# One graph layer: edge rows scattered into three tables, 25 equal node chunks, and sums of up to four tiles in shared columns

## The chip, the cores and the metric

The kernel runs on one core of a Trainium2 chip. Its time is the device time of one launch in microseconds, taken as the median of several runs. The engines are TensorE (PE), VectorE (DVE), ScalarE (ACT), GpSimd (POOL) and SyncE (SP); each works through its own list of instructions in order and waits on semaphores for the others. DMAs are issued from the lists of SP, ACT and POOL and run beside them.

## What is computed

12500 nodes have 128 features each (`x`), and 400000 edges carry a source, a target and a distance. The edges are sorted by target. An edge beyond the cutoff of 10 contributes nothing; with these inputs 71145 edges are near enough.

```python
width = CUTOFF / NUM_RBF * 0.5                      # CUTOFF 10.0, NUM_RBF 50
centers = jnp.linspace(0.0, CUTOFF, NUM_RBF)
rbf = jnp.exp(-(distances[:, None] - centers) ** 2 / (2.0 * width * width))
cut = 0.5 * (jnp.cos(jnp.pi * distances / CUTOFF) + 1.0) * (distances <= CUTOFF)
W = (silu(rbf @ fw1 + fb1) @ fw2 + fb2) * cut[:, None]
messages = (x[src] @ pw + pb) * W
agg = jax.ops.segment_sum(messages, dst, num_segments=num_atoms)
out = _layernorm(x + (x + (silu(agg @ mw1 + mb1) @ mw2 + mb2)))
```

## The kernel before

All arithmetic is float32. The edges are cut into 640 rows of 625, and 128 rows are a row group; there are five. DVE compacts a group: `drop_far` marks edges beyond the cutoff and counts them, ten calls of `shift_by` move the kept edges to the row's front by powers of two (a mask and up to three predicated copies each, L994 to L998), and `pair_up` writes distance and packed ids side by side (L1003, L1004). The rows go to DRAM (`pair_rows`, L385 and L584). The kept edges of all rows, end to end, are the stream from which tiles of 128 edges are cut. To find where a tile begins, PE sums the counts (L769), DVE copies the row ends (`take_ends`), counts those that lie ahead of a tile (`find_rows`), and POOL fetches four row ends by an indirect DMA (`quad`, L561). From these DVE works out three addresses per tile, POOL gathers three pieces (L569), and DVE selects from them (`select_pieces`). The results are the tables of the group: distance, source, target and cutoff weight of every tile, a tile per partition.

There are 564 tiles. Four tiles are a macro (141 macros), four macros a unit (36). The five groups begin at tiles 0, 96, 208, 320 and 436.

At the start, PE and ACT project `x` to `proj_rows` in 25 chunks of 512 nodes (L634, L639, L652; SP stores them, L433), while DVE prepares group 0. ACT then clears the sums `agg` (L664). The loop follows. For each unit SP loads its distances into `dist_bc`, each half broadcast over 64 partitions (L406), and ACT makes the radial functions (L671, L674). For each macro POOL gathers four tiles of 128 projected rows from DRAM by indirect DMAs (L575), into one of four slots, so POOL waits until the message of the macro four before is done. PE's order for macro m is first layer of m+1 (L789), second layer of m (L795, L798), sums of m-1 (L807). ACT applies silu (L679). DVE multiplies PE's result with the gathered rows (message, L1177). To sum messages by target, DVE makes for each tile a 128 x 64 matrix `member` that has the cutoff weight where the edge's target is the n-th after the tile's smallest (L1171); PE multiplies message by member into 64 columns of PSUM, and DVE adds these to `agg` at a column read from a table (`add_tile`, L1193).

The order is written out by hand. DVE's iteration m holds message m, one step of the next group's preparation (`prepare(k, n)`, from three macros after a group starts, one n per macro), node work that is due, then four times an add of macro m-1 and a member of macro m+1. PE, POOL and SP have their own `prepare` with the same counting. Preparing SP's part and the distance loads share SP's list: `store_ends`, `store_rows` and `store_dist` stand ahead of the load of a unit.

A node chunk has 512 nodes (the last 212). Once all edges that can reach it are added (`NODE_AFTER`), PE applies the two node layers (L820, L826, L829), ACT silu (L686), DVE adds twice `x` (`residual`, L1201) and takes statistics (L1207, L1210) and inverse roots (L1215 to L1225), ACT normalises (L695), SP stores. The work of the last three chunks stands behind the loop. If the data break the limits that the tables rely on, a flag (`bad`) sends the kernel into a second, general path behind the loop.

```python
            def add_tile(m, t, start):
                if t == 0:
                    dve.wait_ge(main.summed, m + 1)
                dve.wait_ge(main.added, MACRO * m + t + 1)
                V.tensor_tensor(agg[:, bass.ds(start, WINDOW)], agg[:, bass.ds(start, WINDOW)],
                                ps_sum[m % 2][:, WINDOW * t:WINDOW * (t + 1)], ALU.add).then_inc(main.added, 1)
```

## Time and profile before

| | |
|---|---|
| median of 3 runs | 1004.96 us (1001.94, 1004.96, 1005.08) |
| the profiled execution | 1002.36 us |
| its span on the core | 1000.6 us |
| mean granted TensorE clock in it | 0.794 of full speed |
| busy | PE 64%, DVE 58%, POOL 57%, ACT 36% |
| gathers of the loop (L575) | 564, 967 ns each |

The page of a profile gives the busy time of each engine, the idle time ahead of each group of instructions and what ended it (the releaser), and the chain of waits that ended last, followed back from the end. "Remote" stands for a releaser that the trace doesn't name. "Issue" is time in which an engine waited for nothing that the profile shows. PE's starts are recorded, its ends are modelled. A name with a q behind (SPq, POOLq, DVEq) is the list of instructions of that engine, where DMAs, counters and waits stand. Idle time of an engine that nobody waits for costs nothing.

### The profile page before, as it was taken

The page shows a single profiled execution, that of the slowest core. Times are in us where ns is not written, and L with a number is a line of the kernel's source. Part 1 is how long each engine was busy: PE and PEld are TensorE (multiplying, and loading weights), DVE is VectorE, ACT ScalarE, POOL GpSimd, SP SyncE. Part 2 cuts the span into 40 slices and gives each one's busy share as a digit, 9 for nine tenths or more (in the row PEclk, how much of TensorE's full clock was granted, in tenths as well). Part 3 has the DMA queues.
Part 4 walks back from the last instruction along what each step waited for, and adds up shares of the span by engine and source line. Part 5 has one row for each costly group of instructions (what it writes and reads, how often), then busy time and mean ns, then how long its engine had stood idle before and what let it go on. Part 6 is the DMA issues. An engine that isn't in the chain of part 4 may idle for free.

```text
span 1000.6 us, 12094 instructions
## 1 busy us (share of the span) xinstructions
PE 641.2 (64%) x3572; PEld 546.6 (55%) x3572; DVE 576.2 (58%) x2138; ACT 356.0 (36%) x486; POOL 574.7 (57%) x639
## 2 busy tenths in 40 slices
PE   6945665656755576585647557485737668786574
PEld 5835554645645465474536556374626567665363
DVE  5766853656954554686537359762834444454347
ACT  5983122222232233232421414052333433353253
POOL 4156656666657556756565665566646655665540
PEclk9967777787777777687858888777778887887798
DMA  8951524321315322131424313133421442251112
GB/s 267 331 145 52 159 62 116 89 63 45 84 40 144 85 61 63 45 77 40 136 79 133 86 43 79 38 109 102 105 56 40 107 122 64 59 158 45 46 55 73
DMA packets 56911, 92.65 MB, mean 93 GB/s; under 512 B 12996, under 2 KB 32260, under 8 KB 56840
## 3 DMA queue, kind: packets, MB, share of 16 engines
q1 hardware_dynamic: 37576, 52.14, 17.8%
q0 software_dynamic: 19168, 39.68, 16.1%
q8 instruction: 30, 0.49, 0.2%
q14 instruction: 41, 0.34, 0.1%
q10 hardware_dynamic: 96, 0.00, 0.0%
HBM read 75.40 MB, written 16.37 MB: 92 GB/s over the span
## 4 chain that ended last, share of the span: by engine, by line
another core or an unknown queue 24%; DVE 22%; PE 18%; issue 16%; ACT 15%; DMA 2%; DVEq 1%; SPq 0%; ACTq 0%
PE ps_w L798 5%; PE ps_sum L807 5%; DVE agg L1193 5%; PE ps_h L789 4%; DVE message L1177 4%; ACT act_t L679 2%; ACT L674 2%; ACT L679 2%; ACT square L671 2%; DVE near_dist L998 2%; ACT rbf L674 2%; DVE member L1171 2%; DVE near_ids L998 2%; ACT x_ring L695 2%
## 5 line engine op out<-in xcount | busy, mean ns | idle before, releaser
L575 POOL DMA_INDIRECT gathered<-proj_rows,src_tab x564 | 545.4, 967 | 327.0 <-DVE message L1177 164.6
L807 PE MATMUL ps_sum<-member,message 128*128 128x64 f32 x1128 | 183.2, 317 | 103.5 <-DVE message L1177 83.0
L1177 DVE TENSOR_TENSOR message<-ps_w,gathered 128x512 f32<-128x512 f32 x141 | 97.4, 691 | 261.5 <-remote 126.7
L807 PEld LDWEIGHTS ps_sum<-member,message 128*128 128x128 f32 x1128 | 175.8, 237 | 111.9 <-DVE message L1177 89.7
L679 ACT ACTIVATE act_t<-ps_h 128x512 f32<-128x512 f32 x141 | 81.4, 595 | 420.0 <-remote 271.1
L798 PEld LDWEIGHTS ps_w<-fw_sb,act_t 128*128 128x128 f32 x1128 | 189.0, 237 | 18.5 <-issue 3.9
L795 PE MATMUL ps_w<-bias_rhs,one_lanes 128*128 128x512 bf16 x141 | 65.2, 463 | 205.4 <-ACT act_t L679 152.2
L798 PE MATMUL ps_w<-fw_sb,act_t 128*128 128x128 f32 x1128 | 187.1, 321 | 0.0
L1193 DVE TENSOR_TENSOR agg<-agg,ps_sum 128x64 f32 x564 | 122.2, 217 | 110.5 <-remote 71.1
L789 PE MATMUL ps_h<-rbf,fw_halves 128*128 128x256 f32 x564 | 176.2, 440 | 12.8 <-issue 8.9
L1171 DVE TENSOR_SCALAR member<-iota_f,dst_tab,cut_tab 128x64 f32<-128x64 f32 x564 | 178.0, 326 | 0.9 <-issue 0.5
L795 PEld LDWEIGHTS ps_w<-bias_rhs,one_lanes 128*128 128x128 bf16 x141 | 14.7, 105 | 237.9 <-ACT act_t L679 171.9
L789 PEld LDWEIGHTS ps_h<-rbf,fw_halves 128*128 128x128 f32 x564 | 114.4, 221 | 39.2 <-issue 28.1
L686 ACT ACTIVATE node_act<-ps_node,mb_col 128x512 f32<-128x512 f32 (+1 forms) x24 | 16.2, 677 | 199.5 <-remote 86.9
L679 ACT ACT_TABLE_LOAD x36 | 46.2, 1283 | 0.6
L674 ACT ACT_TABLE_LOAD x35 | 44.9, 1283 | 0.6
L671 ACT ACTIVATE square<-dist_bc,rbf_shift,rbf_scale 128x1024 f32<-128x1024 f32 x36 | 44.4, 1232 | 0.0
L695 ACT ACTIVATE x_ring<-x_ring,shift,rstd 128x128 f32<-128x128 f32 x96 | 39.1, 484 | 4.6 <-DVEq L1225 4.6
L674 ACT ACTIVATE rbf<-square 128x1024 f32<-128x1024 f32 x36 | 38.0, 1057 | 0.4
L998 DVE COPY_PREDICATED near_dist<-moves_now,near_dist 128x624 f32<-128x624 int16 (+9 forms) x50 | 37.3, 746 | 0.2
L998 DVE COPY_PREDICATED near_ids<-moves_now,near_ids 128x624 int32<-128x624 int16 (+9 forms) x50 | 37.2, 745 | 0.0
L996 DVE COPY_PREDICATED move<-moves_now,move 128x624 int16<-128x624 int16 (+8 forms) x45 | 34.3, 763 | 1.5
(154 smaller groups left out, 489.4 us busy)
## 6 DMA issues: line engine op xcount, KB each, us to landing
dist_bc<-tile_dist SPq DMA_DIRECT2D x70, 256.0 KB
x_ring<-in_x SPq DMA_DIRECT2D x48, 256.0 KB, 4.5
gathered<-proj_rows,src_tab POOLq DMA_INDIRECT x564
proj_rows<-x_ring SPq DMA_DIRECT2D x24, 256.0 KB, 3.5
out_nodes<-x_ring SPq DMA_DIRECT2D x24, 256.0 KB
pair_rows<-pairs SPq DMA_DIRECT2D x4, 640.0 KB
near_dist<-in_edge_weight SPq DMA_DIRECT2D x5, 312.5 KB
src_in<-in_src SPq DMA_DIRECT2D x5, 312.5 KB
```

The lines of the kernel that those rows point to most:

```text
L575: nc.gpsimd.indirect_dma_start(out=gathered[:, slot, :], out_offset=None, in_=proj, in_offset=bass.IndirectOffsetOnAxis(ap=table[:, c:c + ...
L671: nc.scalar.activation(square[:, :], dist_bc[:, parity, :, :], ACT.Square, bias=rbf_shift[:, 0:1], scale=rbf_scale[:, 0:1]).then_inc(p.squ ...
L674: nc.scalar.activation(rbf[:, parity, :, :], square[:, :], ACT.Exp, scale=-1.0 / (2.0 * WIDTH * WIDTH)).then_inc(p.rbf_ready, 1)
L679: nc.scalar.activation(act_t[:, parity, :], ps_h[parity][:, :], ACT.Silu).then_inc(p.act_ready, 1)
L789: last = nc.tensor.matmul(ps_h[n % 2][:, 256 * half:256 * half + 256], fw1_halves[:, half, :], rbf[:, parity, n % MACRO, :], start=True, s ...
L795: nc.tensor.matmul(ps_w[n % 2][:, :], one_lanes[:, 0:P], bias_rhs[:, FB2, :, :], start=True, stop=False, skip_group_check=True)
L798: last = nc.tensor.matmul(ps_w[n % 2][:, t * P:(t + 1) * P], act_t[:, n % 2, t * P:(t + 1) * P], fw2_sb[:, :], start=False, stop=True, ski ...
L807: last = nc.tensor.matmul(ps_sum[m % 2][:, WINDOW * t:WINDOW * (t + 1)], message[:, m % 2, t * P:(t + 1) * P], member[:, m % 2, t, :], sta ...
L998: step(V.copy_predicated(kept[:, 0:keep], moves_now[:, s:EDGE_COLS], kept[:, s:EDGE_COLS]))
L1171: V.tensor_scalar(member[:, m % 2, t, :], iota_f[:, 0:WINDOW], dst_tab[k % 2][:, c:c + 1], cut_tab[k % 2][:, c:c + 1], ALU.is_equal, ALU.mult)
L1177: V.tensor_tensor(message[:, n % 2, :], ps_w[n % 2][:, :], gathered[:, MACRO * slot:MACRO * (slot + 1), :].rearrange("p t f -> p (t f)"), ...
L1193: V.tensor_tensor(agg[:, bass.ds(start, WINDOW)], agg[:, bass.ds(start, WINDOW)], ps_sum[m % 2][:, WINDOW * t:WINDOW * (t + 1)], ALU.add). ...
```

## The change

**Rows.** The row groups have 509, 660, 660, 660 and 636 columns. After compaction only the first 144 (group 0) or 192 columns are kept; those past a row's count are marked as far and empty. PE adds the counts to the start of each row in the stream (`sum_starts`, three small matmuls), and one indirect DMA on POOL (`scatter_rows`) writes all 128 rows of a group to three tables in DRAM, row r to table r mod 3, at the row's place in the stream. So in each table the slots between are empty, and the rows that overlap a row's padding lie in another table. The tables are emptied ahead, the first 128 tiles by POOL at the start, the rest by SP behind the loads of unit 2. Pieces are then plain loads of a tile's 128 slots from each table (SP, L424; POOL for group 0), and DVE joins them by a minimum of the distances and an OR of the ids. `row_ends`, quads, indirect piece gathers and addresses of tiles are gone. The step numbers N_ of preparation move by one or two, and SP's `prepare` runs one macro earlier. Copies within a shift step no longer signal a semaphore. The groups begin at tiles 0, 88, 200, 316 and 436.

**Sums.** Tiles 0 to 159 share 64 columns by four, tiles 160 to 303 by two, the rest have their own. PE accumulates the tiles that share in PSUM, and DVE adds once for them: 40 macros with one add, 36 with two, 65 with four. Targets are counted from the smallest of the leading tile, by extra matmuls on the tables (`turn_targets`).

**Chunks.** All 25 node chunks have 500 nodes, 125 rows of four; loads of x in the loop and stores (but the last three) are one transfer of 125 rows. The projection keeps its slices of 512 nodes. Behind the loop stand chunk 24 and the second half of chunk 23.

**Start and loads.** SP loads x first, then the edges of group 0; the edges of group 1 come behind the projection's stores, and `store_dist(0)` by SP behind those. Weights come by POOL's queue. ACT first clears `dist_bc` (a new instruction), whose loads now fill 51 partitions per half. The radial functions of the last unit are made for its one macro.

```diff
-EDGE_COLS = 625
+ROW_COLS = (509, 660, 660, 660, 636)
+KEPT = (144, 192, 192, 192, 192)
+THIRDS = 3
-GROUP_STARTS = (0, 96, 208, 320, 436, TILES)
+GROUP_STARTS = (0, 88, 200, 316, 436, TILES)
+SHARED = ((160, 4), (304, 2), (TILES, 1))
...
-                    sp.dma_start(dist_bc[64 * half:64 * half + 64, parity, 0:macros, :],
-                                 v.rearrange("m t s -> m (t s)").partition_broadcast(64)).then_inc(loaded[parity], 16)
+                    sp.dma_start(dist_bc[64 * half:64 * half + RBF + 1, parity, 0:macros, :],
+                                 v.rearrange("m t s -> m (t s)").partition_broadcast(RBF + 1))\
...
+            def load_pieces(k):
+                sp.wait_ge(rows_stored, 16 * (k + 1))
+                for c in range(THIRDS):
+                    sp.dma_start(pieces[c][:, :, :].rearrange("p s c -> p (s c)"),
+                                 table_part(c, GROUP_STARTS[k], P)).then_inc(pieces_loaded, 16)
...
-            def gather_quad(k):
-            def gather_pieces(k):
+            def scatter_rows(g):
+                pool.wait_ge(addressed, g + 1)
+                pool.wait_ge(compacted, g + 1)
                 nc.gpsimd.indirect_dma_start(
+                    out=slot_tables, out_offset=bass.IndirectOffsetOnAxis(ap=address_i[:, 0:1], axis=0),
+                    in_=pairs[:, 0:KEPT[g], :].rearrange("p s c -> p (s c)"), in_offset=None).then_inc(rows_stored, 16)
...
                 for t in range(MACRO):
-                    last = nc.tensor.matmul(ps_sum[m % 2][:, WINDOW * t:WINDOW * (t + 1)],
+                    at = WINDOW * (t // n)
+                    last = nc.tensor.matmul(ps_sum[m % 2][:, at:at + WINDOW],
                                             message[:, m % 2, t * P:(t + 1) * P], member[:, m % 2, t, :],
-                                            start=True, stop=True)
+                                            start=(t % n == 0), stop=(t % n == n - 1))
...
+                keep = min(cols - s, KEPT[g]) if s >= 256 else cols - s
...
+            def select_ids(k):
+                done(V.scalar_tensor_tensor(out=row_ids[:, :], in0=pieces[0][:, :, 1], scalar=0, in1=pieces[1][:, :, 1],
+                                            op0=ALU.logical_shift_left, op1=ALU.bitwise_or))
...
+                done(V.tensor_tensor(row_dist[:, :], pieces_f[0][:, :, 0], pieces_f[1][:, :, 0], ALU.min))
...
-            residual(ENDING)
             for t in range(MACRO):
                 add_tile(m, t, starts[t])
-            statistics(ENDING)
-            residual(CHUNKS - 2)
-            statistics(CHUNKS - 2)
-            roots(ENDING, 2)
-            residual(CHUNKS - 1)
-            statistics(CHUNKS - 1)
-            roots(CHUNKS - 1, 1)
+            residual(LAST - 1)
+            statistics(LAST - 1)
+            roots(LAST - 2, 2)
+            residual(LAST)
+            statistics(LAST)
+            roots(LAST, 1)
```

POOL's list before, from the start's last pieces into the loop, in runs of equal instructions; `gathered` is a tile's 128 projected rows, `quad` and `piece` serve the preparation:

```order
L569 DMA piece<-pair_rows,address_i 128x256 x3
L588 DMA tile_dist<-row_dist 96x128
L575 DMA gathered<-proj_rows,src_tab 128x128 x28
L561 DMA quad<-row_ends,row_at_i 128x4
L575 DMA gathered<-proj_rows,src_tab 128x128 x32
L569 DMA piece<-pair_rows,address_i 128x256 x3
L575 DMA gathered<-proj_rows,src_tab 128x128 x64
```

and the same place after the change; `slot_tables` are the three tables:

```order
L604 DMA slot_tables<-pairs,address_i 217344x2
L617 DMA piece<-slot_tables 128x256 x3
L609 DMA gathered<-proj_rows,src_tab 128x128 x60
L604 DMA slot_tables<-pairs,address_i 217344x2
L609 DMA gathered<-proj_rows,src_tab 128x128 x88
```

Between two groups' gathers stands one scatter, where a quad and three pieces stood.

DVE's list before, one early iteration of the loop with a shift step (`moves_now`, `move`, `near_dist`, `near_ids`) and a step of `find_rows`:

```order
L1177 TENSOR_TENSOR message<-ps_w,gathered 128x512
L994 TENSOR_SCALAR moves_now<-move 128x625
L996 COPY_PREDICATED move<-moves_now,move 128x617
L998 COPY_PREDICATED near_dist<-moves_now,near_dist 128x617
L998 COPY_PREDICATED near_ids<-moves_now,near_ids 128x617
L1021 TENSOR_SCALAR ended<-ends,first 128x256
L1022 TENSOR_REDUCE row_at<-ended 128x1
L1025 CAST row_at_i<-row_at 128x1
L1193 ISA
L1193 TENSOR_TENSOR agg<-agg,ps_sum 128x64
L1171 TENSOR_SCALAR member<-iota_f,dst_tab,cut_tab 128x64
L1193 ISA
```

and after, the iteration with the same kind of step:

```order
L1242 TENSOR_TENSOR message<-ps_w,gathered 128x512
L1070 TENSOR_SCALAR moves_now<-move 128x660
L1072 COPY_PREDICATED move<-moves_now,move 128x652
L1073 COPY_PREDICATED near_dist<-moves_now,near_dist 128x652
L1074 COPY_PREDICATED near_ids<-moves_now,near_ids 128x652
L1258 ISA
L1258 TENSOR_TENSOR agg<-agg,ps_sum 128x64
L1236 TENSOR_SCALAR member<-iota_f,dst_tab,cut_tab 128x64 x4
```

Before, the add and the member stand four times in turn; now one add is followed by four members, and the shift acts on more columns.

## Rows read from the trace of the kernel before

**Rows 1.** The page: span, busy time by engine, and the chain that ended last.

```profile
span 1000.6 us, 12094 instructions
...
PE 641.2 (64%) x3572; PEld 546.6 (55%) x3572; DVE 576.2 (58%) x2138; ACT 356.0 (36%) x486; POOL 574.7 (57%) x639
...
another core or an unknown queue 24%; DVE 22%; PE 18%; issue 16%; ACT 15%; DMA 2%; DVEq 1%; SPq 0%; ACTq 0%
```

**Rows 2.** Timeline of start and loop's ends: start us, us, instruction [idle before <-releaser].

```profile
7.17 1.28 ACT L639 ACT_TABLE_LOAD   x1 [7.17 <-PE ps_w L742]
...
54.12 0.29 DVE L1061 TENSOR_SCALAR from_next<-iota_f,splits 128x128 int32<-128x128 f32 x1 [8.80 <-DMA piece<-pair_rows,address_i]
...
55.23 11.24 ACT L664 ACTIVATE agg<-ones_cols 128x2560 f32<-128x2560 f32 x5 [1.41 <-issue]
...
70.97 0.98 DVE L1171 TENSOR_SCALAR member<-iota_f,dst_tab,cut_tab 128x64 f32<-128x64 f32 x4 [0.15 <-DVE counts L985]
...
75.75 0.69 DVE L1177 TENSOR_TENSOR message<-ps_w,gathered 128x512 f32<-128x512 f32 x1 [3.80 <-PE ps_w L798]
...
984.08 0.68 DVE L1177 TENSOR_TENSOR message<-ps_w,gathered 128x512 f32<-128x512 f32 x1
```

**Rows 3.** The page's costliest groups: line, instruction, count | busy us, mean ns | idle before, releaser.

```profile
L575 POOL DMA_INDIRECT gathered<-proj_rows,src_tab x564 | 545.4, 967 | 327.0 <-DVE message L1177 164.6
...
L1177 DVE TENSOR_TENSOR message<-ps_w,gathered 128x512 f32<-128x512 f32 x141 | 97.4, 691 | 261.5 <-remote 126.7
...
L679 ACT ACTIVATE act_t<-ps_h 128x512 f32<-128x512 f32 x141 | 81.4, 595 | 420.0 <-remote 271.1
...
L1193 DVE TENSOR_TENSOR agg<-agg,ps_sum 128x64 f32 x564 | 122.2, 217 | 110.5 <-remote 71.1
```

**Rows 4.** Waits of POOL: us in total, times, longest.

```profile
POOL gathered L575 <- DVE message L1177: 164.6, 53, 11.1
POOL gathered L575 <- issue: 159.3, 510, 1.7
...
POOL quad L561 <- DVEq L1026: 15.8, 4, 4.4
```

**Rows 5.** Timeline of 306 to 335 us, on PE, DVE, ACT and POOL.

```profile
309.85 1.05 PE L798 MATMUL ps_w<-fw_sb,act_t 128*128 128x128 f32 x8
...
322.98 0.69 DVE L1177 TENSOR_TENSOR message<-ps_w,gathered 128x512 f32<-128x512 f32 x1 [10.23 <-remote]
...
332.17 1.09 ACT L679 ACTIVATE act_t<-ps_h 128x512 f32<-128x512 f32 x2 [17.75 <-remote]
...
332.21 0.22 DVE L1193 TENSOR_TENSOR agg<-agg,ps_sum 128x64 f32 x1 [8.53 <-remote]
...
332.57 0.21 DVE L1193 TENSOR_TENSOR agg<-agg,ps_sum 128x64 f32 x1
...
334.74 0.94 POOL L575 DMA_INDIRECT gathered<-proj_rows,src_tab  x1 [6.09 <-DVE message L1177]
```

**Rows 6.** Single lines: duration ns min/median/max, first and last start, forms.

```profile
L569 POOL DMA_INDIRECT piece<-pair_rows,address_i x15: 940/946/1002, 47.6 to 677.0; - x15
...
L561 POOL DMA_INDIRECT quad<-row_ends,row_at_i x5: 939/945/1573, 19.9 to 621.1; - x5
...
L998 DVE COPY_PREDICATED near_dist<-moves_now,near_dist x50: 290/834/881, 9.9 to 658.0; 128x624 f32<-128x624 int16 x5, 128x623 f32<-128x623 int16 x5, 128x621 f32<-128x621 int16 x5, 128x617 f32<-128x617 int16 x5
```

**Rows 7.** SP's longest wait, first distance loads, and the queue's packets, 57 to 75 us.

```profile
SPq L385 <- DVEq L1005: 183.5, 4, 49.7
...
58.50 2.00 SPq L406 DMA_DIRECT2D dist_bc<-tile_dist  x3
...
q1 hardware_dynamic: 1632, 1.57, 39.0%
```

**Rows 8.** Timeline of DVE behind the last adds.

```profile
987.25 0.86 DVE L1207 BATCH_NORM_STATS2 stats<-x_ring 128x6 f32<-128x128 f32 x4
988.15 0.38 DVE L1210 BATCH_NORM_AGGREGATE mean_var<-stats 128x2 f32<-128x6 f32 x4
```

More of the change, by code:

```diff
@@ L50, in group_of, with sharing @@
     return k, MACRO * m - GROUP_STARTS[k]
+SHARED = ((160, 4), (304, 2), (TILES, 1))
+def sharing(m):
+    return next(tiles for end, tiles in SHARED if MACRO * m < end)
+ADDED_BY = [0]
+for _m in range(MACROS):
+    ADDED_BY.append(ADDED_BY[-1] + MACRO // sharing(_m))
 ALL_TILES = EDGES // P
@@ L211, in build @@
-        row_start = sb("row_start", [P, 1])
-        address = sb("address", [P, 3])
-        address_i = sb("address_i", [P, 3], I32)
-        left = sb("left", [P, 1])
-        held = sb("held", [P, 1])
+        address_i = sb("address_i", [P, 1], I32)
+        near_count = sb("near_count", [P, 1])
         worse = sb("worse", [P, 1])
         bad = sb("bad", [P, 1])
-        pieces = [sb(f"piece{i}", [P, P, 2], I32) for i in range(3)]
-        piece_f = pieces[0].bitcast(F32)
-        from_next = [sb(f"from_next{i}", [P, P], I32) for i in range(2)]
+        pieces = [sb(f"piece{i}", [P, P, 2], I32) for i in range(THIRDS)]
@@ L222, in build @@
+        pieces_f = [piece.bitcast(F32) for piece in pieces]
+        row_ids = sb("row_ids", [P, P], I32)
         row_dist = sb("row_dist", [P, P])
@@ L437, in _ @@
[L437 to L438 removed]
+            for i in range(SLICES):
+                sp.wait_ge(proj_copied, i + 1)
+                for lo, hi in in_parts(slice_rows(i)):
+                    sp.dma_start(slice_of(proj, i)[lo:hi, :], ring_of(i, lo, hi)).then_inc(proj_stored[i % RING], 16)
+                if 2 <= i and i - 2 + RING < SLICES:
+                    sp.wait_ge(proj_stored[(i - 2) % RING], 16 * slice_transfers(i - 2))
+                    load_x(i - 2 + RING)
@@ L487, in _ @@
                 nodes(m)
-            for i in range(ENDING, CHUNKS):
+            for i in range(LAST - 2, CHUNKS):
                 store_out(i)
@@ L1002, in pair_up @@
                 settle()
-                step(V.tensor_scalar(pairs[:, :, 1], near_ids[:, :], 0, None, ALU.bitwise_or))
-                done(V.tensor_copy(pairs_f[:, :, 0], near_dist[:, g % 2, :]))
+                V.scalar_tensor_tensor(out=pairs[:, 0:n, 1], in0=within[:, 0:n], scalar=0, in1=near_ids[:, 0:n],
+                                       op0=ALU.logical_shift_left, op1=ALU.bitwise_and)
+                done(V.tensor_tensor(pairs_f[:, 0:n, 0], near_dist[:, g % 2, 0:n], behind[:, 0:n], ALU.max))
```

635 lines of the change are left out of this document (318 added, 317 removed).

## The prediction, made before the changed kernel was run

> **What bounds the kernel now.** Read the page's first lines first [rows 1]: in 1000.6 us no engine is full. PE is busy 64%, DVE 58%, POOL 57%, ACT 36%. The chain of waits that ended last [rows 1] has no owner either: 24% lies at "another core or an unknown queue", 22% on DVE, 18% on PE, 16% at issue. So the kernel is bound by waiting between engines, and the next view to read is who waits.
>
> The loop of 141 macros takes most of the span. Its first message comes at 75.75 us and its last at 984.08 [rows 2], which is 908.3 us / 140 = 6.49 us a macro. The floor that POOL alone sets is lower: a gather takes 0.967 us [rows 3] and is followed by 0.30 us of issue [rows 4], 1.27 us, times four = 5.1 us a macro. POOL's waits [rows 4] show what fills the gap: 164.6 us, in 53 waits, until a message of DVE has freed one of the four slots that POOL may run ahead.
>
> Why are messages late while POOL runs? The stretch from 306 to 335 us shows it [rows 5]. POOL issues gathers back to back up to 328.65 (334.74 less 6.09 of idle). PE's second layer stands there at 309.85, modelled to end at 310.90, yet the message that needs it starts at 322.98 after 10.23 us of idle DVE. ACT starts its next activations at 332.17, after 17.75 us of idle. By then POOL has stopped (it waits for a message) and everything moves at once: two activations and, at 332.21, the adds. In other words, PE's results reach the others late while POOL's gathers run, and the backlog of macros is worked off in a burst when POOL stops. The totals fit: ACT act_t waits 271.1 us on something "remote", DVE message 126.7, DVE agg 71.1 [rows 3]. I don't know why; I use it as the trace shows it. A macro's time is then POOL's own run (5.1 us) plus a share of the burst, in which PE, ACT and DVE set the pace.
>
> **The change part by part.**
>
> *Indirect DMAs on POOL.* Each group had one quad and three pieces through POOL, now one scatter; the pieces come by plain DMAs from SP. Four of the five groups do so inside the loop: 16 indirect DMAs go, 4 come. A piece costs 0.946 us [rows 6] plus 0.30 of issue, 1.25; 16 x 1.25 = 20.0 us out. A scatter of 128 rows isn't in the trace. The nearest rows are the piece (128 rows of 1 KB, 0.95) and the slowest quad (1.57) [rows 6]; I take the piece, 4 x 1.25 = 5.0, at most 4 x 1.9 = 7.6. Net -15.0 us of POOL's run. The quads also made POOL wait 15.8 us for DVE [rows 4]. Since such a stop lets the backlog drain, I count it at nothing, and -15.8 as the far bound; the near bound of the whole term is 0, if each saved microsecond returns as a wait for a message. I take -15.0, because POOL's run is what the messages are held back behind [rows 5].
>
> *Waits added there.* On POOL the scatter waits for DVE's pairs and address; the gathers of that macro stand behind it, and behind them the messages. It stands five macros after DVE's step in numbering, and POOL may run only four ahead, so the wait is about the rest of one DVE iteration, under 3 us by the copies of rows 6, four times. On SP the piece loads wait for the scatter, and the distance loads and x and out transfers stand behind them. SP already blocked up to 49.7 us for the compaction at the same place [rows 7], so I count 0, with +12 (4 x 3) in the range.
>
> *Adds on DVE.* Adds fall from 564 to 40 + 72 + 260 = 372, so 192 go. An add takes 217 ns busy [rows 3], but the adds and members overlap: adds of one macro start 0.36 us apart with a member between (332.21, 332.57) [rows 5], and four members alone take 0.98, 0.245 each [rows 2]. One add less frees 0.115 us, 192 x 0.115 = 22 us of DVE. Most of DVE's time lies beside POOL's run. By DVE's 22% of the chain [rows 1] it is worth 0.22 x 22 = -4.9 us; bounds 0 and -22. Where DVE is no longer late, PE's sums of the tiles are next, and their number stays.
>
> *Preparation on DVE.* Out: selecting the pieces, finding rows, pairs of 640 columns, all on [128 x 128] to [128 x 640] tiles. In: two marks, pairs of 192 columns, four combinings and a few checks. The shifts act on 660 columns for 625 and are cut to 192 in the last steps. At 0.88 us for 624 columns, the longest, against 0.29 for 113, the shortest (1.15 ns a column) [rows 6], 35 columns on three copies in eight steps add 35 x 1.15 ns x 24 = 1.0 us a group, about what the shorter last steps and pairs give back. I count 0, with -8 to +8 us of DVE, 2 us of time by the same 22%.
>
> *Start.* Before, DVE waited 8.80 us for the pieces, which came at 54.12 [rows 2]. With 509 columns for 625, nine shift steps for ten and one scatter in place of a store and three gathers, the pieces come some 10 us earlier (27 copies and 9 masks at 116 x 1.15 ns less, one step of some 2.8 us less, and two thirds of the 8.80), so this leaves the path. The path that stays is ACT's: projection, 11.24 us of clearing the sums from 55.23, then radial, first layer and the first message at 75.75 [rows 2]. The clearing of the distance buffer is new on ACT (2048 columns, where five clears of 2560 take 11.24 us: 1.8 us) and stands before the projection, where ACT idled 7.17 us [rows 2]; x comes earlier and hides it. What isn't hidden: the distances are now stored by SP after the projection table is complete, behind 1 MB of edge loads, and only then loaded in broadcast. The first loads were issued at 58.50 [rows 7]. I expect them at 59 to 61, and take +2 us for the first message, from -2 (x and with it the projection earlier) to +10 (below).
>
> *Distance loads.* They fetch 51 partitions, not 64: 72 loads of 204 packets of 1 KB for 256, a fifth less. At the start the queue moved 1632 packets in 18 us at 39.0% of 16 engines [rows 7], 0.39 x 16 x 18 / 1632 = 69 ns each. Over all 16 engines a unit (408 packets) takes 408 x 69 ns / 16 = 1.8 us, hidden behind some eight macros of lead: 0.
>
> The Trainium skill, DMA: Bandwidth & Descriptors, section "Why a DMA increments its semaphore by 16 and not by 1", speaks against this: a DMA of SP uses the largest number of engines up to 16 that divides the slowest dimension, so 64 partitions use 16 engines and 51 would use 3; the same rule makes the 125-row x and out transfers use 5. The sum would then be that of the slower rival below. No row here has 51 partitions.
>
> *Tail.* Before, DVE worked after the last adds on the statistics of chunk 22, residual and statistics of 23, their roots, then 24 [rows 8]. Now chunk 22's statistics (0.86 + 0.38) lie in the loop: -1.2 us. Chunk 24 has 500 nodes, not 212; its matmuls and activation lie beside DVE's roots of the chunks ahead. Its store grows from 53 to 125 rows, at most +1. I count -1.
>
> Sum: -15.0 - 4.9 + 2 - 1 = -18.9 us. The profiled execution took 1002.4 us (span 1000.6 and 1.8 around it); 1002.4 - 18.9 = 983.5. The three runs shown lie on both sides of that execution (1001.94, 1004.96, 1005.08), so I add nothing: **983 us**. The own range of this case is 965 to 998.
>
> **The rivals.**
>
> *Nothing arrives.* The burst, not POOL's run, sets the macro: POOL waits 164.6 us for messages [rows 4], and 15 us less run only lengthen these waits. For it: no engine is full. Against it: at 306 to 328 the run itself holds the messages back. Price: both loop terms are lost, start and tail stay: 1002.4 + 2 - 1 = 1003, 997 to 1007.
>
> *Slower, by narrow loads.* If the distance loads of 51 rows go over few engines, say three, a unit takes 408 x 69 ns / 3 = 9.4 us for 1.8. At the start that lies open: 2 us + 7.6 = +10 before the first message, and again in part for unit 1. In the loop 36 such loads share their engines with the gathers, and a gather's rows on these engines land late. Against it: gathers and loads run several macros ahead. The loop gains 19.9 us; with +10 at the start and -1 at the tail 10.9 remain, so it decides from 10.9 / 36 = 0.3 us a unit. At 0.8 us a unit (each of its 16 gathers held up by 50 ns, less than one packet of 69): 1002.4 - 19.9 + 10 - 1 + 29 = 1020; range 1004 to 1030.
>
> *Much faster.* POOL loses its stops and DVE its adds, and the bursts become shorter. If half of the 164.6 us of waits goes too: 983 - 82 = 901, and a quarter gives 942. For it: DVE and POOL lie in one loop through the slots. Against it: PE's late results are not touched by any edit. Range 900 to 960.
>
> That the change does not do what it says, that is, that the general path runs, is excluded: the counts of rows and groups in these inputs stay within the new limits, so only the fast path runs.
>
> **How the numbers follow.** Chances: forecast 0.50, nothing arrives 0.20, slower by narrow loads 0.15, much faster 0.15. About 0.3% (3 us) is what a measurement of this kernel tells from no change, so "same" is 1002 to 1008. Faster: 0.50 + 0.15 + two fifths of the second case (0.08) = 0.73. Same: the rest of that case, 0.12. Slower: 0.15. The range leaves out the lower half of the much faster case (0.08) and most of the slower one (0.12): 942 to 1008.
>
> **What would show it.** POOL's indirect DMAs outside gathers fall from 20 to 5, at about 1 us each; the loop from first to last message falls from 908 to about 888 us; waits of gathers for messages stay near 165. L1193's successor counts 372 adds. The first message lies at 74 to 80; if it is past 83, or the distance loads land over 6 us after issue, the narrow loads are real. The tail from last message to end stays near 15.5 us. It would be wrong if the sum of POOL's waits grew by what its run lost, or if waits on the piece loads or the scatter appear among DVE's longest.

## The result and the profile after

The changed kernel takes 955.22 us (median of 9 runs, 950.31 to 964.35); the kernel before took 1004.71 in the same rounds (10 runs). The ratio, taken from the fast executions alone, is 0.9517 with a 95% interval of 0.948 to 0.9553. That is 49 us less, where the forecast of 983 was 22 less. The direction was right, and less than half of the size was forecast. The 955 lie below the range that the forecast gave as its own case (965 to 998) and within that of its rival "much faster" (900 to 960).

The page of the changed kernel, with the lines that answer to [rows 1] and [rows 3] (line, instruction, count | busy us, mean ns | idle before, releaser):

```profile
span 946.3 us, 11714 instructions
...
PE 633.5 (67%) x3609; PEld 544.2 (58%) x3609; DVE 532.1 (56%) x1900; ACT 357.5 (38%) x487; POOL 573.1 (61%) x636
...
another core or an unknown queue 26%; DVE 26%; PE 22%; issue 14%; ACT 8%; DMA 2%; DVEq 2%; SPq 0%; POOL 0%; POOLq 0%
...
L609 POOL DMA_INDIRECT gathered<-proj_rows,src_tab x564 | 552.7, 980 | 321.2 <-issue 164.2
L1242 DVE TENSOR_TENSOR message<-ps_w,gathered 128x512 f32<-128x512 f32 x141 | 97.1, 689 | 282.3 <-remote 178.1
...
L716 ACT ACTIVATE act_t<-ps_h 128x512 f32<-128x512 f32 x141 | 82.5, 595 | 341.9 <-remote 179.4
...
L1258 DVE TENSOR_TENSOR agg<-agg,ps_sum 128x64 f32 x372 | 80.6, 217 | 90.8 <-remote 64.9
```

The adds are 372, as counted. The picture is the old one: no engine is full, and ACT and DVE still wait for results of PE with "remote" as the releaser. For `act_t` these waits of ACT fell from 271.1 to 179.4 us. DVE's for messages rose from 126.7 to 178.1, and ACT's for the node layers rose too, before and after:

```profile
ACT node_act L686 <- remote: 86.9, 7, 20.9
```

```profile
ACT node_act L722 <- remote: 135.6, 13, 17.0
```

With the adds (71.1 and 64.9), the waits put down to "remote" sum to 555.8 us before and 558.0 after. So, as far as one execution of each shows, the change moved these waits and did not lower them.

The timeline, at the places of [rows 2]:

```profile
52.63 11.24 ACT L701 ACTIVATE agg<-ones_cols 128x2560 f32<-128x2560 f32 x5 [1.41 <-issue]
67.41 1.24 ACT L708 ACTIVATE square<-dist_bc,rbf_shift,rbf_scale 128x1024 f32<-128x1024 f32 x1 [3.54 <-DMA dist_bc<-tile_dist]
...
53.87 0.99 POOL L609 DMA_INDIRECT gathered<-proj_rows,src_tab  x1 [12.96 <-SPq L470]
...
76.57 0.69 DVE L1242 TENSOR_TENSOR message<-ps_w,gathered 128x512 f32<-128x512 f32 x1 [11.68 <-PE ps_w L855]
...
929.82 0.68 DVE L1242 TENSOR_TENSOR message<-ps_w,gathered 128x512 f32<-128x512 f32 x1
```

The first message comes 0.8 us later than before, and the tail from the last message is as long (946.3 - 929.8 = 16.5, before 1000.6 - 984.1 = 16.5). The whole gain lies in the loop: 853.2 us from the first to the last message, 908.3 before. The two profiled executions lie 54.3 us apart, 5 more than the medians: the one of the changed kernel is the fastest of its executions.

POOL's list tells where. First its two ends, in the line of the gathers before and after (duration ns min/median/max, first and last start):

```profile
L575 POOL DMA_INDIRECT gathered<-proj_rows,src_tab x564: 938/944/1852, 60.0 to 969.5; - x188
```

```profile
L609 POOL DMA_INDIRECT gathered<-proj_rows,src_tab x564: 946/952/1931, 53.9 to 919.1; - x188
```

The gathers begin 6.1 us earlier, their stream is 44.3 us shorter (909.5 to 865.2), and the last message follows the last gather 3.9 us sooner (14.6 to 10.7). POOL's waits (total us, times, longest), before, where [rows 4] has the others, and after:

```profile
POOL piece L569 <- issue: 9.9, 13, 3.4
POOL piece L569 <- DMA pair_rows<-pairs: 6.7, 2, 5.8
```

```profile
POOL gathered L609 <- issue: 164.2, 514, 4.4
POOL gathered L609 <- DVE message L1242: 144.0, 49, 7.3
...
POOL slot_tables L604 <- issue: 1.2, 4, 0.3
```

and the scatter's line:

```profile
L604 POOL DMA_INDIRECT slot_tables<-pairs,address_i x5: 1004/1007/1059, 34.0 to 627.7; - x5
```

| POOL's stream of gathers, us | before | after | difference |
|---|---|---|---|
| gathers, busy | 545.4 | 552.7 | +7.3 |
| gathers, issue | 159.3 | 164.2 | +4.9 |
| waits for messages | 164.6 | 144.0 | -20.6 |
| quads and pieces, then scatters, busy (16 x 0.945, 4 x 1.007) | 15.1 | 4.0 | -11.1 |
| idle ahead of pieces, then scatters (issue 9.3, a DMA 0.9) | 10.2 | 1.2 | -9.0 |
| waits at the quads for DVE | 15.8 | 0 | -15.8 |

Of the pieces' waits, 0.6 us of issue and the 5.8 stand ahead of the loop and aren't in the table. It sums to -44.3, the whole difference. The indirect DMAs that left take 20.1 us net, with the idle time ahead of the pieces (I had said 15.0). The other 24 us net are waits of POOL, 36.4 less, and gathers a little slower. I had left those waits as they were but for 5 us. The table rests on one execution of each kernel; in the changed kernel's repeat below, the waits for messages are 148.2.

### The profile page after: what moved, and what is told of

Same layout as the page of the kernel before. It is cut to its first block, busy times and chain, and to the rows that moved or that the text cites. A ratio compares the mean times of both kernels' runs of the same rounds, so it can differ in the third digit from the quotient of the medians.

```text
span 946.3 us, 11714 instructions
## 1 busy us (share of the span) xinstructions
PE 633.5 (67%) x3609; PEld 544.2 (58%) x3609; DVE 532.1 (56%) x1900; ACT 357.5 (38%) x487; POOL 573.1 (61%) x636
## 4 chain that ended last, share of the span: by engine, by line
another core or an unknown queue 26%; DVE 26%; PE 22%; issue 14%; ACT 8%; DMA 2%; DVEq 2%; SPq 0%; POOL 0%; POOLq 0%
PE ps_sum L866 6%; PE ps_w L855 6%; PE ps_h L846 5%; DVE message L1242 4%; DVE agg L1258 3%; DVE member L1236 3%; DVE near_dist L1073 2%; DVE near_ids L1074 2%; ACT act_t L716 2%; PE ps_w L852 2%; DVE move L1072 1%; DVE stats L1271 1%; ACT L716 1%; ACT L711 1%
## 5 line engine op out<-in xcount | busy, mean ns | idle before, releaser
L609 POOL DMA_INDIRECT gathered<-proj_rows,src_tab x564 | 552.7, 980 | 321.2 <-issue 164.2
L1242 DVE TENSOR_TENSOR message<-ps_w,gathered 128x512 f32<-128x512 f32 x141 | 97.1, 689 | 282.3 <-remote 178.1
L716 ACT ACTIVATE act_t<-ps_h 128x512 f32<-128x512 f32 x141 | 82.5, 595 | 341.9 <-remote 179.4
L855 PEld LDWEIGHTS ps_w<-fw_sb,act_t 128*128 128x128 f32 x1128 | 185.0, 233 | 22.2 <-issue 7.4
L855 PE MATMUL ps_w<-fw_sb,act_t 128*128 128x128 f32 x1128 | 184.6, 317 | 2.1 <-issue 1.7
L1236 DVE TENSOR_SCALAR member<-iota_f,dst_tab,cut_tab 128x64 f32<-128x64 f32 x564 | 162.3, 331 | 1.4 <-issue 0.7
L1258 DVE TENSOR_TENSOR agg<-agg,ps_sum 128x64 f32 x372 | 80.6, 217 | 90.8 <-remote 64.9
L722 ACT ACTIVATE node_act<-ps_node,mb_col 128x500 f32<-128x500 f32 x24 | 16.2, 677 | 216.2 <-remote 135.6
L708 ACT ACTIVATE square<-dist_bc,rbf_shift,rbf_scale 128x1024 f32<-128x1024 f32 (+1 forms) x36 | 43.8, 1215 | 7.4 <-DMA dist_bc<-tile_dist 5.1
L730 ACT ACTIVATE x_ring<-x_ring,shift,rstd 125x128 f32<-125x128 f32 x96 | 39.2, 483 | 1.6 <-DVEq L1290 1.6
L711 ACT ACTIVATE rbf<-square 128x1024 f32<-128x1024 f32 (+1 forms) x36 | 37.4, 1039 | 0.4
L1073 DVE COPY_PREDICATED near_dist<-moves_now,near_dist 128x628 f32<-128x628 int16 (+25 forms) x49 | 36.1, 736 | 0.2
L1074 DVE COPY_PREDICATED near_ids<-moves_now,near_ids 128x628 int32<-128x628 int16 (+25 forms) x49 | 35.7, 728 | 0.0
L1072 DVE COPY_PREDICATED move<-moves_now,move 128x628 int16<-128x628 int16 (+23 forms) x44 | 33.8, 769 | 1.5
```

The lines of the kernel that those rows point to most:

```text
L609: nc.gpsimd.indirect_dma_start(out=gathered[:, slot, :], out_offset=None, in_=proj, in_offset=bass.IndirectOffsetOnAxis(ap=table[:, c:c + ...
L711: nc.scalar.activation(rbf[:, parity, 0:macros, :].rearrange("p m s -> p (m s)"), square[:, 0:n], ACT.Exp, scale=-1.0 / (2.0 * WIDTH * WID ...
L716: nc.scalar.activation(act_t[:, parity, :], ps_h[parity][:, :], ACT.Silu).then_inc(p.act_ready, 1)
L855: last = nc.tensor.matmul(ps_w[n % 2][:, t * P:(t + 1) * P], act_t[:, n % 2, t * P:(t + 1) * P], fw2_sb[:, :], start=False, stop=True, ski ...
L1073: V.copy_predicated(near_dist[:, g % 2, 0:keep], moves_now[:, s:s + keep], near_dist[:, g % 2, s:s + keep])
L1074: step(V.copy_predicated(near_ids[:, 0:keep], moves_now[:, s:s + keep], near_ids[:, s:s + keep]))
```

## Experiments

The chips differ: on some the kernel before takes about 1005 us and the changed one 0.952 of it, on others 1021 and 0.941. So each run is compared with the reference that goes with its kind of chip: the run of the changed kernel repeated on a chip of the second kind, and the result above for the first. The reference wasn't run on every chip: the runs with five parts undone, eight slots, plain loads and more work for PE stand on another chip of the second kind than their reference, and the runs of the first kind on two chips of which neither is known to be that of the result. A difference of two ratios is uncertain by about 1% of the time on the second kind, and by 0.5 to 0.8% on the first. So a part that gives back half a per cent can't be told from nothing.

**The reference again.** No edit.

> The changed kernel itself, as the reference of this chip for the three runs beside it. On the first chip it took 0.952 of the kernel before; every theory expects 0.945 to 0.958 here.

0.9407 (0.9322 to 0.9493), 960.1 us against 1021.3: on this chip the change gains 61 us. Why the chips differ wasn't tried.

**Single parts undone.** The sums:

```diff
-SHARED = ((160, 4), (304, 2), (TILES, 1))
+SHARED = ((TILES, 1),)
```

> The changed kernel with one part undone: every tile has its own 64 columns again and DVE adds 564 times; all else is as changed. Theory as predicted (an add frees 0.115 us of DVE, of which 22% counts): the time rises by 5 us, to about 960. Rival, sums are the main part (each add is also a step on the way from PE to DVE and back to PE, because the sums of macro m wait for the adds of macro m-2): it rises by 25 to 40 us, to 980 to 995. Rival, sums do nothing: 955.

0.9465 (0.9379 to 0.9551): +0.6%, 6 us, not told from nothing. The sums aren't the main part.

POOL's indirect DMAs:

```diff
...
+                        spare(k, 1)
+                        spare(k, 2)
+                    elif n == 10:
+                        spare(k, 0)
...
```

> The changed kernel with 12 more indirect DMAs on POOL, three in each of the four groups prepared in the loop, at the places where the quads and the pieces stood; each gathers 128 rows into columns that nobody reads. Theory as predicted (POOL's run is what sets the loop): 12 x 1.25 = 15 us more, about 970. Rival, POOL's extra work is covered by its waits for messages: within 3 us of 955. Rival, each holds PE's results back further: more than 15 us.

0.9553 (0.9488 to 0.9619): +1.5%, 15 us, as expected. With the uncertainty that is 4 to 26 us, so the rival of more than 15 isn't out. POOL's waits for messages rose as well, to 162.8 us in 56 waits (148.2 in the reference).

The distance loads:

```diff
-                    sp.dma_start(dist_bc[64 * half:64 * half + RBF + 1, parity, 0:macros, :],
+                    sp.dma_start(dist_bc[64 * half:64 * half + 64, parity, 0:macros, :],
...
```

> The changed kernel with the distance loads over 64 partitions per half as before, where it has 51. Theory as predicted: the loads cost nothing in the loop; at the start the first radial function no longer waits for them, 3 us less, about 952. Rival, narrow loads use few DMA engines and hold the gathers up: 10 us less or more, below 945. Rival, the fewer bytes of the 51 partitions are part of the gain: 5 to 15 us more, 960 to 970.

0.9456 (0.9379 to 0.9533): +0.5%. The first message came at 73.27, 3.1 us earlier than in the reference (76.33), as expected, and nothing of that shows in the time. The rival of the forecast, that narrow loads make the kernel slower (1020), is out but for these 3 us at the start.

Spare adds on DVE, in the places of those left out:

```diff
...
+                    elif m >= 1:
+                        dve.wait_ge(spare_added, spares[0])
+                        spares[0] += 1
+                        V.tensor_tensor(spare[:, :], spare[:, :], spare_ones[:, :], ALU.add).then_inc(spare_added, 1)
```

> The changed kernel, sharing kept, with 192 spare adds on DVE in the places of those that were left out: each 128 x 64, waiting for the spare add ahead of it, reading no PSUM and waiting for no result of PE. Theory: what an add costs is DVE's time (22 us in all, 22% of it on the path): 5 us more, 960. Rival, all of DVE's time is on the path: 22 us more, 977. Rival, what an add costs is its wait for PE: no change here, 955, while the kernel without sharing loses.

0.949 (0.9422 to 0.9558): +0.8%, 8 us, not told from nothing either. As far as can be told, adds that don't wait for PE cost as much as the adds undone above (6 us), but whether an add costs its time on DVE or its wait for PE isn't shown. The rival of 22 us lies just outside the uncertainty (19 at most).

DVE's signals:

```diff
-                    V.copy_predicated(move[:, 0:cols - s], moves_now[:, s:cols], move[:, s:cols])
+                    step(V.copy_predicated(move[:, 0:cols - s], moves_now[:, s:cols], move[:, s:cols]))
...
```

> The changed kernel in which every copy of a shift step, the first copy of a pair and every statistics instruction on DVE signals its semaphore again, as before: about 370 more signals in the loop, no other instruction or wait. Theory as predicted (I counted these signals at nothing): within 3 us of the reference. Rival, the signals of DVE are what holds PE's results back: 15 to 40 us more than the reference.

0.9461 (0.9391 to 0.9531): +0.5%, too little to be told from nothing.

The transfers of 125 rows:

```diff
-    return in_parts(CHUNK_ROWS) if i % CHUNKS >= LAST - 2 else [(0, CHUNK_ROWS)]
+    return in_parts(CHUNK_ROWS)
...
```

> The changed kernel with x loads and output stores of the loop split into 112 and 13 rows, so that they go over more DMA engines. Theory as predicted: these transfers are hidden, within 3 us of the reference. Rival, long bursts on all engines delay the gathers and the narrow transfers of the change are part of its gain: 5 to 20 us more.

0.9465 (0.94 to 0.953): +0.6%, too little as well.

**Parts undone together.** The edits of the sums, the indirect DMAs and the signals in one kernel:

> The changed kernel with three parts undone at once: no sharing of sums, the 12 indirect DMAs of POOL back, DVE's signals back. If the parts add up as each alone did (about 0, 7 and the result beside this one), it stands 7 us plus that result above the reference. Rival, the parts cover each other (POOL and DVE wait for one another through the four slots, and either alone is hidden by the other): 30 to 45 us more than the reference, close to the kernel before.

0.9598 (0.954 to 0.9657): +1.9%, 20 us (9 to 30). The sum of the three is 2.6%; the difference is within the uncertainty, so that they cover each other isn't shown. It is far from everything: about two thirds of the gain are elsewhere. POOL's waits for messages came to 169.0 us, where they are 148.2 in the reference. With the loads and the transfers too:

> The changed kernel with five parts undone at once: no sharing, the 12 indirect DMAs back, DVE's signals back, 64 partitions in the distance loads, x loads and stores over more engines. Theory now: these parts are what the change brought, each a few us, covering each other in part: 20 to 30 us over the changed kernel, 0.965 to 0.975 of the kernel before, the rest being in parts not undone. Rival, together they are everything: 0.99 to 1.00.

0.9689 (0.9614 to 0.9765): +2.8%, 29 us (17 to 40) of the 61 gained on this kind of chip. POOL waits for messages as long as in the kernel before (164.6):

```profile
POOL gathered L611 <- DVE message L1254: 168.3, 58, 6.9
POOL gathered L611 <- issue: 158.2, 505, 1.3
```

**The stop at the quads**, on top of the five:

```diff
                     elif n == 10:
+                        pool.wait_ge(row_found, k)
                         spare(k, 0)
...
```

> The kernel with five parts undone, and a sixth: the first of the three spare indirect DMAs of each group waits on POOL for DVE's step, as the quad did before (it waited 15.8 us there). Theory: POOL's stop at the quad is part of what the change removed, so the time rises by 10 to 16 us, to 0.98 to 0.985 of the kernel before. Rival, as I predicted, a stop lets the backlog drain and costs nothing: within 4 us of the kernel with five parts undone (0.969).

0.9768 (0.9728 to 0.9808), on a chip of the first kind: +2.5% over 0.9517, where the five parts gave +2.8% over theirs. So the stop costs nothing that shows, though a cost below about 9 us would not show, as the two runs stand on chips of different kinds. The spare gather did wait for DVE, and POOL's waits for messages are shorter by more:

```profile
POOL gathered L612 <- issue: 163.7, 517, 1.3
POOL gathered L612 <- DVE message L1259: 147.8, 46, 7.1
...
POOL gathered L638 <- DVEq L1232: 13.5, 4, 5.9
```

147.8 + 13.5 = 161.3 against 168.3. The first and last message lie 897.9 us apart in both executions (72.22 and 970.12 here, 71.36 and 969.27 there).

**Equal row groups**, with the old starts of groups, and nothing else undone:

```diff
-ROW_COLS = (509, 660, 660, 660, 636)
+ROW_COLS = (625, 625, 625, 625, 625)
-KEPT = (144, 192, 192, 192, 192)
+KEPT = (192, 192, 192, 192, 192)
-GROUP_STARTS = (0, 88, 200, 316, 436, TILES)
+GROUP_STARTS = (0, 96, 208, 320, 436, TILES)
```

> The changed kernel with five equal row groups of 625 columns, 192 kept in each, and the group starts of the kernel before; scatter, tables and all else as changed. Theory as predicted: the group's compaction at the start isn't on the path, and the shifts in the loop are as long: within 4 us of the changed kernel (0.952 of the kernel before where that takes 1005, 0.941 where it takes 1021). Rival, the shorter first group is part of the 20 to 30 us that the undone parts leave unexplained: 8 us more or above.

0.9657 (0.9605 to 0.9708): +1.4%, 14 us (8 to 20), clear of the 4 that I expected at most. The gathers begin at 57.0, where they begin at 53.9, but that is not the groups' doing: in both kernels the first gather waits for SP's last store of the projection (L470), and in the mixed version below, on the same chip and with the unequal groups, the gathers begin at 57.5. That version takes 0.9546, 1.1% less than this one, and has 865.1 us from the first to the last message for 874.8 here. So the loss lies in the loop, where POOL waits longer for messages (the gathers' line, and POOL's wait; 144.0 in the changed kernel, 148.2 in the repeat, 152.2 in the mixed version):

```profile
L609 POOL DMA_INDIRECT gathered<-proj_rows,src_tab x564: 946/952/1860, 57.0 to 939.0; - x188
```

```profile
POOL gathered L609 <- DVE message L1242: 161.2, 56, 12.2
```

**What holds the messages back.** More slots for POOL's lead:

```diff
-SLOT_MACROS = 4
+SLOT_MACROS = 8
```

> The changed kernel with eight slots of gathered rows where it has four, so that POOL may run eight macros ahead; the memory was there. Theory as predicted (messages come in bursts and POOL's waits of some 144 us for messages are what its run adds to): with twice the lead POOL waits less, 20 to 60 us less in all. Rival, POOL's waits are only the reverse side of late results on PE: within 5 us.

1.0005 (0.9958 to 1.0052): +6%, 61 us, against the expectation and its rival. Timeline of POOL and DVE at the start of its loop:

```profile
56.06 0.99 POOL L609 DMA_INDIRECT gathered<-proj_rows,src_tab  x1 [15.49 <-SPq L470]
...
77.47 0.69 DVE L1242 TENSOR_TENSOR message<-ps_w,gathered 128x512 f32<-128x512 f32 x1 [10.16 <-issue]
100.58 0.69 DVE L1242 TENSOR_TENSOR message<-ps_w,gathered 128x512 f32<-128x512 f32 x1 [18.35 <-remote]
...
115.30 0.95 POOL L609 DMA_INDIRECT gathered<-proj_rows,src_tab  x1 [6.75 <-DVE message L1242]
```

POOL gathers without a stop for a message from 56 to 108.55, and in that time DVE makes two messages, 23 us apart. So here a longer run of gathers goes with results held back longer. They aren't all held back: in the changed kernel POOL gathers from 77.53 to 98.87 without a stop, and messages start at 81.22, 85.54 and 90.94. With eight slots PE's matmuls for the second message (L855) start at 78.35 and take 1.05 us together, 21 us ahead of that message. Another part of the lateness lies in PE's own list: the eight matmuls of the third message start at 84.53 (four), 86.32, 87.72, 88.45 and 90.55, with idle "issue" between them. Where the 61 us stand is another matter. POOL waits 133.9 us for messages, 14 less than in the repeat, but 55.3 at the scatters for DVE, where it was 14.9, and 18.6 at a gather for DVE's table. As one sum these waits grew by 44.7 us (163.1 to 207.8), and so did POOL's stream of gathers, by 44.6; the other 17 lie between the last gather and the last message (17.3 to 34.3). What of that comes from held results and what from the earlier arrival at the scatters wasn't separated. Fewer slots:

```diff
-SLOT_MACROS = 4
+SLOT_MACROS = 2
```

> The changed kernel with two slots of gathered rows for four. Theory after the run with eight slots (+6%): the longer POOL's gathers run without a stop, the longer PE's results stay back, so fewer slots are no loss or a gain: 930 to 965 us on a chip where the changed kernel takes 960. Rival, POOL's lead is needed to hide the gathers: 10% more.

and the same with 3:

> The changed kernel with three slots of gathered rows for four. Theory as for two slots: 930 to 960 us on a chip where the changed kernel takes 960. Rival, four is the best number and less lead costs: 3% more.

0.9602 (0.9531 to 0.9672) with two and 0.9507 (0.9463 to 0.9551) with three, on a chip of the first kind: +0.9%, just past the uncertainty, and -0.1%. So what holds from eight slots to four doesn't go on below four: fewer slots gain nothing, and the theory isn't borne out there. The waits put down to "remote" sum to 449 us with two slots, 614 with three, 558 and 590 with four, 704 with eight. None of the numbers tried beats four clearly.

Plain loads by POOL for the gathers (the messages are those of other rows):

```diff
-                nc.gpsimd.indirect_dma_start(
-                    out=gathered[:, slot, :], out_offset=None, in_=proj,
-                    in_offset=bass.IndirectOffsetOnAxis(ap=table[:, c:c + 1], axis=0)).then_inc(done, 16)
+                nc.gpsimd.dma_start(gathered[:, slot, :], proj[P * (c % 90):P * (c % 90) + P, :]).then_inc(done, 16)
```

> The changed kernel with each gather on POOL replaced by a plain load of 128 neighbouring rows of the same size by POOL, so the messages are those of other rows; POOL's instruction takes about 0.55 us in place of 0.98. Theory as predicted, that POOL's run sets the loop: 564 x 0.43 = 240 us less, or until PE sets the pace, 100 us less at the least. Rival, results of PE come late whatever POOL does: within 20 us of the changed kernel.

0.6889 (0.6819 to 0.6959): 0.25 below the reference's 0.9407, some 257 us less. And with POOL kept busy by a memset behind each load:

```diff
...
+                if table is not src_tab[0] or done in main.gathered:
+                    step(nc.gpsimd.memset(spare_wide[:, :], 0.0))
```

> The changed kernel with plain loads by POOL for the gathers (messages of other rows) and, behind each, a memset of 128 x 440 on POOL that nobody reads, so that POOL is as busy as with the gathers (0.55 + 0.5 us a tile). Theory: it is the indirect gather, not POOL's time, that holds PE's results back: the time stays within 30 us of the kernel with plain loads alone (710), unless POOL's own list, 4 x 1.3 us a macro, becomes the bound at about 800. Rival, a busy POOL is enough: 900 or more.

0.8315 (0.8289 to 0.8341), 838 us. The waits of POOL, then those of DVE:

```profile
POOL gathered L610 <- POOL spare_wide L612: 165.2, 554, 0.7
...
POOL gathered L610 <- DVE message L1243: 3.4, 2, 2.0
```

```profile
DVE message L1243 <- DMA gathered<-proj_rows: 153.0, 57, 10.4
DVE message L1243 <- PE ps_w L856: 45.3, 17, 10.4
```

Here POOL's list is longer than with gathers, 1.33 us a tile (307.4 of loads, 277.3 of memsets and 165.2 of issue over 564) for 1.27 (552.7 and 164.2), and it runs through: it waits 3.4 us for messages, and DVE waits for the loads. In both versions with plain loads "remote" has gone from the waits of every engine (558.0 us in the changed kernel). So a busy POOL alone doesn't hold PE's results back; that goes with the indirect gathers. The edit changes two things at once, how POOL issues the DMA and which rows are read, neighbouring ones in place of scattered ones, and no run separates them. The path isn't settled.

More work for PE:

```diff
-                pe.wait_ge(main.msg_ready, m + 1)
...
+                for _ in range(8):
+                    nc.tensor.matmul(ps_sum[m % 2][:, 256:512], ident_halves[:, 0:P], ident_halves[:, 0:256],
+                                     start=True, stop=True)
+                pe.wait_ge(main.msg_ready, m + 1)
...
```

> The changed kernel with 8 extra bf16 matmuls of 256 columns per macro into PSUM columns that nobody reads, standing where PE waits for the message. Theory: PE's results reach the others late because PE sits idle with results unfinished at the lower clock; with more work in its list they come out earlier, and the time falls by 10 us or more. Rival, PE's work itself is on the path: the time rises by 15 to 60 us. Rival, neither: within 5 us.

0.9725 (0.9633 to 0.9816): +3.2%, 32 us (19 to 45) for 114 us more of busy PE (742.3 for 628.6). The mean granted clock rose to 0.856 from 0.815, and the kernel gained nothing by it: more work on PE doesn't free the results, and a bit over a quarter of what it adds counts (32 of 114).

**A mixed version.** The distance loads split, so that the same 51 partitions come over more engines:

```diff
-                    sp.dma_start(dist_bc[64 * half:64 * half + RBF + 1, parity, 0:macros, :],
+                    for lo, hi in ((0, 48), (48, RBF + 1)):
+                        sp.dma_start(dist_bc[64 * half + lo:64 * half + hi, parity, 0:macros, :],
...
```

> The changed kernel with each distance load split into 48 and 3 partitions, so that the same 51 partitions come over more DMA engines. At the start the first radial function waited 3.5 us for narrow loads, and with 64 partitions the first message came 3.1 us earlier. Theory: what helped in the loop was the fewer bytes, so this version keeps that and gains the 3 us of the start: 0.3% under the changed kernel. Rival, what helped in the loop was that few engines carry the loads and the gathers' own engines stay free: 3 us earlier at the start, but 6 to 10 us more in the loop, as with 64 partitions.

0.9546 (0.9503 to 0.9588) against 0.9517 (0.948 to 0.9553): no gain. The first message came at 74.88, where the other versions with gathers and unsplit loads of 51 partitions have it between 75.42 and 78.27, and nothing of that shows in the time. Bytes and engines stay undecided, since the two intervals overlap. No version here that makes the same messages beats the changed kernel clearly.

## Why the prediction was wrong

The direction, the place (the loop) and the reading of the waits held; the size failed, and it failed in one step: the loop's sum took POOL's waits for messages and for the quads as they stood, apart from 4.9 us ("waits of gathers for messages stay near 165"). They fell from 180.4 to 144.0, 36.4 us less (32.2 in the repeat). Beyond the 4.9, no part of the sum had a term for that.

- **Indirect DMAs on POOL, -15.0.** The term was mis-sized by little: 20.1 us left by the table above, and 12 put back cost 15 us by the run. That these 15 meet the term so well is in part luck, as the run leaves 4 to 26 us.
- **The quads' stop, counted at nothing.** The run that put it back bears that price out as far as it can tell: POOL then waits less for messages. As far as these two profiles show, the two kinds of wait stand for each other, so only their sum may be read, and it is this sum that fell.
- **Adds on DVE, -4.9.** 6 us by undoing them, 8 by spare adds in their places. Neither is told from nothing, and neither speaks against the term.
- **Preparation on DVE, 0.** Here lies the largest single miss that a run shows. The unequal row groups with their starts are worth 14 us. I had priced the columns of the copies and found them even, and had not asked how the groups' shape sets what stands in each iteration. Which of the three numbers in that edit does it, and by what path, wasn't tried.
- **Small edits counted at nothing** (signals, loads, transfers). Each gives about half a per cent, none of them told from zero alone; with sums and indirect DMAs they make 2.8%, where the three without loads and transfers make 1.9%.
- **Start, +2.** The first message came 0.8 us later, and ACT waited 3.54 us for the first distance load, near the forecast. POOL's gathers began 6.1 us earlier, as they no longer wait for DVE's table, and I had no term for that. Little more than half of it lasts: before, the 17th gather started at 81.39 without a wait, and now it starts at 77.53, after 3.23 us of waiting for the first message. What the earlier start is worth in the whole time wasn't tried.
- **Tail, -1.** 16.5 us as before, 0.
- **The 51 partitions.** At the start the narrow loads are slower: ACT waits 3.54 us for them, and with 64 or with 48 + 3 partitions not at all. SP's six loads lasted 14.45 us, where six of 64 partitions lasted 10.42; the 2.00 of [rows 7] are only the first three of those, in a view that ends at 60 us. From 57 to 75 us the queue's packets took 15.3% of 16 engines, the time of 2.4 engines, for 39.0% before [rows 7]. By the rule of the Trainium skill (DMA: Bandwidth & Descriptors, "Why a DMA increments its semaphore by 16 and not by 1"), a load of 51 partitions goes over three engines, the largest number up to 16 that divides 51. The trace agrees with it as far as the start shows. The price of the rival, a loop slower by 29 us, isn't there in the changed kernel; in the version with plain loads and memsets, whose loop is faster, ACT waits 69.7 us for these loads.

The rivals: "nothing arrives" and "slower" are out. "Much faster" had the right mechanism, fewer waits of POOL, and a price that was too high: a fifth of the 180.4 us went (36.4), where it took a quarter or half of 164.6. Its counterargument, that PE's late results are not touched by any edit, held as well: the waits put down to "remote" kept their sum. It had been given a chance of 0.15, and the stated range of 942 to 1008 holds the 955 only through it.

What stays open is which part lowers POOL's waits, and by what path. The five parts give 2.8% of 5.9% (with the quads' stop 2.5% of 4.8%), the row groups 1.4%. Together they weren't undone, so it isn't shown that they add up; the rest, about one to two per cent if they do, wasn't traced to a part.

The rows that show the distance loads at the start, before and after (SP's list, start us, us, and the queue's packets from 57 to 75 us):

```profile
58.50 10.42 SPq L406 DMA_DIRECT2D dist_bc<-tile_dist  x6
```

```profile
57.26 14.45 SPq L445 DMA_DIRECT2D dist_bc<-tile_dist  x6
...
q1 hardware_dynamic: 894, 0.90, 15.3%
```

## What to carry to other kernels

Where two engines wait for each other through a few slots, read the waits of the engine that paces the loop as one sum, and give that sum a term of its own: here POOL's list lost 20 us and its waits another 36. An edit whose instructions cost nothing may still cost time, as the row groups did (14 us), so give such a part a range and not a zero. Read a start at two events, where the pacing engine begins and where it first waits: of the 6.1 us that POOL began earlier, 3.9 were left at the first message. And compare rows over the same instructions: a view that ends in the middle of a group shows only part of its time.

## What the runs showed of the hardware

While POOL issues indirect gathers, many results of PE reach the other engines late. With plain loads of neighbouring rows in their place the kernel falls to 0.689 of the kernel before, and with POOL as busy as before but by plain loads and memsets to 0.832. In neither is any wait put down to "remote", where the changed kernel has 558.0 us of such waits. With twice the slots, one run of POOL from 56 to 108.55 us let two messages through, and the kernel became 61 us slower. So a longer lead of gathers can cost more than it hides; a shorter one, of two or three macros, gained nothing. What the path is by which gathers and PE's results meet, no run here shows.
